# Four pre-activation conv layers on eight images: fewer resident raw units, the next image's routing head inside the diagonal layer, four result buffers

**Profiler page.** One profiled execution on the slowest core, in us unless ns is written; L12 is line 12 of the kernel. 1 busy time (PEld: TensorE's weight loads), 2 busy tenths in 40 slices (PEclk: granted clock), 3 DMA queues, 4 the chain that ended last, 5 costly groups with the idle time before them and its releaser, 6 DMA issues.

```text
span 3332.9 us, 123262 instructions
## 1 busy us (share of the span) xinstructions
PE 2807.2 (84%) x51470; PEld 1329.2 (40%) x51470; DVE 1463.7 (44%) x2600; ACT 1149.2 (34%) x1099; POOL 681.8 (20%) x2122
## 2 busy tenths in 40 slices
PE   2999859998699986999769997699976999769997
PEld 1355323463244532344323543245632445224453
DVE  6453444434444344443444434444343443444431
ACT  1333323333333333333333333333332333323334
POOL 2221212212122121221212212122121221212211
PEclk9999989998899988999989999899988999989998
DMA  8775587755877558775677756876577764776645
GB/s 296 197 200 153 212 278 196 199 156 214 272 196 194 160 227 263 197 193 150 257 244 195 188 146 275 241 196 181 136 292 227 194 184 133 306 219 185 170 123 204
DMA packets 115304, 687.57 MB, mean 206 GB/s; under 512 B 30976, under 2 KB 31616, under 8 KB 34048
## 3 DMA queue, kind: packets, MB, share of 16 engines
q0 software_dynamic: 56320, 339.54, 33.9%
q1 hardware_dynamic: 58368, 339.46, 33.2%
HBM read 137.01 MB, written 134.49 MB: 81 GB/s over the span
## 4 chain that ended last, share of the span: by engine, by line
PE 80%; DMA 7%; issue 6%; DVE 4%; POOL 1%; ACT 1%; DVEq 0%; POOLq 0%; ACTq 0%
PE psum L818 66%; PE psum L847 13%; DMA image<-x 5%; DMA image<-image 3%; DVE stats L613 1%; DVE early_agg L617 1%; ACT image L507 1%; PE psum L864 0%; DVE stats L602 0%; DVE agg L642 0%; PE psum L945 0%; POOL image L403 0%; POOL root L362 0%; POOL image L445 0%; DVE agg L617 0%
## 5 line engine op out<-in xcount | busy, mean ns | idle before, releaser
L818 PE MATMUL psum<-image,square_w 64*32 64x512 f32 x40960 | 2254.0, 598 | 124.0 <-issue 72.8
L818 PEld LDWEIGHTS psum<-image,square_w 64*32 64x32 f32 x40960 | 1097.0, 107 | 1245.9 <-issue 1223.3
L507 ACT ACTIVATE image<-psum,square_offset 128x1024 f32<-128x1024 f32 x768 | 856.1, 1116 | 1637.1 <-PE psum L818 1418.5
L612 DVE BATCH_NORM_STATS2 stats<-image 128x6 f32<-128x512 f32 x768 | 533.4, 695 | 1273.3 <-ACT image L507 1272.4
L847 PE MATMUL psum<-image,diagonal_w 64*32 64x512 f32 x8192 | 496.9, 627 | 106.2 <-issue 76.9
L613 DVE BATCH_NORM_STATS2 stats<-image 128x6 f32<-128x512 f32 x768 | 519.5, 676 | 0.0
L403 POOL DMA_DIRECT2D image<-image x360 | 177.0, 492 | 1533.2 <-PE psum L818 943.2
L602 DVE BATCH_NORM_STATS2 stats<-image 128x6 f32<-128x512 f32 x512 | 314.2, 679 | 297.3 <-DMA image<-x 283.5
L523 ACT ACTIVATE stage<-psum,offset 128x1024 f32<-128x1024 f32 x232 | 251.2, 1112 | 366.7 <-DMA out<-stage 150.8
L847 PEld LDWEIGHTS psum<-image,diagonal_w 64*32 64x32 f32 x8192 | 170.5, 111 | 406.7 <-issue 405.7
L405 POOL DMA_DIRECT2D image<-image x360 | 176.5, 490 | 5.3 <-issue 2.0
(11 more groups left out here) (79 smaller groups left out, 466.7 us busy)
## 6 DMA issues: line engine op xcount, KB each, us to landing
image<-image SPq DMA_DIRECT2D x752, 259.0 KB, 5.1
image<-image POOLq DMA_DIRECT2D x744, 259.0 KB, 5.2
image<-x POOLq DMA_DIRECT2D x128, 1036.0 KB, 14.5
out<-stage SPq DMA_DIRECT2D x128, 1024.0 KB, 12.2
image<-image SPq DMA_DIRECT2D x16, 194.2 KB, 3.7
image<-image POOLq DMA_DIRECT2D x16, 194.2 KB, 8.0
image<-image POOLq DMA_DIRECT2D x32, 64.8 KB, 7.3
image<-image SPq DMA_DIRECT2D x16, 64.8 KB, 3.3
```

Of the source, the lines that this page charges most:

```text
L507: nc.scalar.activation(image[:, u, 2 * m:2 * m + 2, at:at + W], psum[:, n % 4, :, :], ACT.Identity, bias=square_offset[:, :], scale=1.0).t ...
L612: nc.vector.bn_stats(stats[:, u, 2 * m, :], image[:, u, 2 * m, at:at + W])
L818: last = nc.tensor.matmul(psum[Q * cg:Q * cg + Q, n % 4, h, :], *p[t], start=(t == 0), stop=(t == taps(layer) - 1), tile_position=(SIDE * ...
```

**Old kernel.**

| | before |
|---|---|
| time, median of 3 runs | 3332.78 us (3331.75 to 3339.37) |
| the profiled execution, its own time | 3334.63 us |
| its span | 3332.9 us, clock 0.934 |
| TensorE matmul busy | 2807.2 us (84%) |
| VectorE / ScalarE / GpSimd busy | 44% / 34% / 20% |
| DMA | 687.57 MB, mean 206 GB/s |

**Task.**

```python
def _gn(v, G=8, eps=1e-5):      # mean and variance over 2 channels x 512 x 512
    ...
x = x + _L0_conv_ref(_gn(x), w_experts, bias, fc_w, fc_b)  # 3x3, reflect padding, weights mixed by softmax(pooled @ fc_w.T + fc_b)
x = x + _L1_conv_ref(_gn(x), weight)                       # 3x3, circular
x = x + _L2_conv_ref(_gn(x), weight)                       # 3x3, circular
x = x + _L3_conv_ref(_gn(x), filter_w)                     # 5 taps on the diagonal, zero padding 2
```

**Modification.** The image buffer has 25 slots, and the three result buffers become four slots of it. Units 10 to 15 of the next image, and unit 4, are read during layer 2 into result slots for their statistics only ("peeked"). Units 10 to 15 are read again during units 0 to 5 of layer 0, and unit 4 in the diagonal layer. Units 5 and 3 are loaded after layers 0 and 1, units 0, 1, 2 after layer 2, units 6 to 9 and 4 in the diagonal layer. The four TensorE steps of the head move from behind the diagonal layer to behind its halves 21, 23, 25 and 29; the first shifted rows are copied from turn 11 on, and the capture follows the last store. The weights of layer 0 use a mean and statistics of their own (`raw_mean`, `raw_stats`), and the waits for all 16 reflected units become waits for the ones used.

```diff
-AHEAD = 5
-SHIFTED = 2
-SLOTS = 22
+SLOTS = 25
+RAW_SLOTS = (16, 17, 18, 19, 8, 21, 15, 14, 13, 12, 16, 17, 18, 19, 20, 21)
+FIRST_SLOTS = (9, 10, 11, 9, 10, 11, 9, 10, 11, 9, 10, 11, 13, 14, 15)
...
-RING_SLOTS = (17, 18, 16)
-CAPTURE_SLOTS = (21, 19, 21)
-STAGES = 3
+RING_SLOTS = (16, 17, 18)
+CAPTURE_SLOTS = (23, 19, 20)
+STAGE_SLOTS = (22, 23, 24, 20)
+STAGES = len(STAGE_SLOTS)
+LATE = 10
+PEEKED = (10, 11, 12, 13, 14, 15, 4)
+PEEK_AT = (0, 1, 2, 6, 7, 8, 11)
+PEEKS = 3
+RESIDENT = (5, 3, 0, 1, 2, 6, 7, 8, 9)
...
+MEAN_AFTER, VARIANCE_AFTER, LOGITS_AFTER, FLAT_AFTER = 21, 23, 25, 29
...
 sync and gpsimd, first_rows
-                    level = sp.to_reg(following * (LAYERS * HALVES) - HALVES + (2 * ORDER.index(u + 1) + 2))
+                    level = sp.to_reg(following * (LAYERS * HALVES) - HALVES + (2 * ORDER.index(FIRST_SLOTS[u] - 1) + 2))
...
 sync, stores
                 for turn in range(UNITS):
-                    if turn == UNITS - 1:
+                    if turn == 11:
                         with sp.If(img < N_IMG - 1):
                             first_rows(img + 1)
                     store(img, turn)
...
+                with sp.If(img < N_IMG - 1):
+                    first_capture(img + 1)
...
 gpsimd
+            def peek_next(img, j):
+
+                following = ...
+                if j >= PEEKS:
+                    level = pool.to_reg(raw_stats_level(img + 1, j - PEEKS + 1))
+                    pool.wait_ge(filled, 1)
+                    pool.wait_ge(raw_stats_done, level)
+                pool.dma_start(slot_run(peek_slot(j)), dram_unit(x, following, PEEKED[j])).then_inc(peeked[j], DMA)
+
+            def load_late(img, u):
+
+                if u == LATE:
...
+                    pool.wait_ge(capture_lower, level)
...
+                    pool.wait_ge(capture_upper, level)
+                if u == 14:
+                    with pool.If(img > 0):
+                        level = pool.to_reg(img * (out_uses(3) * DMA))
+                        pool.wait_ge(filled, 1)
+                        pool.wait_ge(x_out[3], level)
+                pool.dma_start(slot_run(native(0, u)), dram_unit(x, img, u)).then_inc(raw_in[u], DMA)
...
+                        if layer == 0 and u < UNITS - LATE:
+                            load_late(img, LATE + u)
+                        if layer == 0 and 3 <= u < 3 + UNITS - LATE:
+                            reflect_raw(img, LATE + u - 3)
+                        if layer == 2 and u in PEEK_AT:
+                            with pool.If(img < N_IMG - 1):
+                                peek_next(img, PEEK_AT.index(u))
                     with pool.If(img < N_IMG - 1):
-                        if layer == 0:
-                            load_after(img, 15, 0, HALVES - 1)
-                        if layer == 1:
-                            load_after(img, 14, 1, HALVES - 1)
+                        for u in ((5,), (3,), (0, 1, 2))[layer]:
+                            load_after(img, u, layer, HALVES - 1)
...
                 with pool.If(img < N_IMG - 1):
-                    for u in (13, 12, 11):
-                        load_after(img, u, LAST - 1, HALVES - 1)
+                    for u in range(4):
+                        reflect_raw(img + 1, u)
                     level = pool.to_reg(img + 1)
                     pool.wait_ge(filled, 1)
                     pool.wait_ge(edge_conv, level)
-                    for u in range(10, -1, -1):
-                        load_after(img, u, LAST, 2 * ORDER.index(u + AHEAD - 1) + 1)
-                        reflect_next(img, u + 5)
-                    for u in range(4, -1, -1):
-                        reflect_next(img, u)
+                    for u in (6, 7, 8, 9, 4):
+                        load_after(img, u, LAST, 2 * ORDER.index(native(0, u) - 1) + 1)
                 inverse_root(layer_level(img + 1, 0))
                 with pool.If(img < N_IMG - 1):
                     first_rows(img + 1)
+                    for u in range(4, LATE):
+                        reflect_raw(img + 1, u)
+                    first_capture(img + 1)
...
 vector
+                    if layer == 2 and n - 6 in [2 * u for u in PEEK_AT]:
+                        with dve.If(img < N_IMG - 1):
+                            peek_statistics(img, PEEK_AT.index((n - 6) // 2))
...
-                    for u in range(UNITS - 1, -1, -1):
+                    for u in RESIDENT:
...
 tensor
-                    level = pe.to_reg(img * UNITS + (u + 1 if layer else UNITS))
+                    level = pe.to_reg(img * UNITS + (u + 1))
...
-                raw_mean(img + 1)
-                variance(img + 1)
-                routing_logits(img + 1)
-                level = pe.to_reg(layer_level(img + 1, 0))
-                pe.wait_ge(filled, 1)
-                pe.wait_ge(weights_done, level)
-                flat_square(0)
+                    if n == MEAN_AFTER:
+                        raw_group_mean(img + 1)
+                    if n == VARIANCE_AFTER:
+                        variance(img + 1)
+                    if n == LOGITS_AFTER:
+                        routing_logits(img + 1)
+                    if n == FLAT_AFTER:
...
+                        flat_square(0)
```

More of the change, by code:

```diff
@@ L63, in build @@
         image = sb("image", [P, SLOTS, K, WP])
-        stage = sb("stage", [P, STAGES, K, W])
         edge_all = sb("edge_all", [P, EDGE_COLS])
@@ L80, in build @@
         stats = sb("stats", [P, UNITS, K, 6])
+        raw_stats = sb("raw_stats", [P, UNITS, K, 6])
+        raw_mean = sb("raw_mean", [P, 1])
         agg = sb("agg", [P, 2])
@@ L111, in build @@
         raw_in = [sem(f"raw_in{u}") for u in range(UNITS)]
+        peeked = [sem(f"peeked{v}") for v in PEEKED]
+        raw_stats_done = sem("raw_stats_done")
         x_out = [sem(f"x_out{k}") for k in range(STAGES)]
@@ L173, in native @@
         def native(layer, u):
-            return u + AHEAD if layer == 0 else u
+            return RAW_SLOTS[u] if layer == 0 else u
         def shifted(layer, u):
@@ L178, in shifted @@
                 return CAPTURE_SLOTS[layer]
-            return u + SHIFTED if layer == 0 else RING_SLOTS[u % RING]
+            return FIRST_SLOTS[u] if layer == 0 else RING_SLOTS[u % RING]
         def buffer_dmas(b):
@@ L216, in slot_run, with stage_rows, peek_slot, raw_stats_level @@
             return image[:, slot, :, :].rearrange("p k w -> p (k w)")
+        def stage_rows(turn):
+            return slot_run(STAGE_SLOTS[turn % STAGES])[:, 0:K * W]
+        def peek_slot(j):
+            return STAGE_SLOTS[j % PEEKS]
+        def raw_stats_level(c, units):
+            return c * UNITS + units
         def rows_of(slot, first, n, k=0, rows=K):
@@ L232, in next_rows @@
                     sp.wait_ge(conv_done, level)
[L233 to L240, removed]
+                level = sp.to_reg(img * UNITS + (u + 2))
                 sp.wait_ge(filled, 1)
@@ L254, in first_rows, with first_capture @@
                     next_rows(following, 0, u)
+            def first_capture(following):
+                level = sp.to_reg(following * (out_uses(1) * DMA))
+                sp.wait_ge(filled, 1)
+                sp.wait_ge(x_out[1], level)
                 capture(following, 0)
             def capture(img, layer):
-                if layer > 0:
-                    level = sp.to_reg(conv_level(img, layer - 1, HALVES - 1 if layer == 2 else 2 * 14 + 1))
+                if layer == 1:
+                    level = sp.to_reg(conv_level(img, 0, 2 * 13 + 1))
                     sp.wait_ge(filled, 1)
                     sp.wait_ge(conv_done, level)
-                level = sp.to_reg(img * UNITS + (1 if layer else UNITS))
+                level = sp.to_reg(img * UNITS + 1)
                 sp.wait_ge(filled, 1)
@@ L283, in store @@
                 sp.dma_start(dram_unit(out, img, ORDER[turn]),
-                             stage[:, turn % STAGES, :, :].rearrange("p k w -> p (k w)")).then_inc(x_out[turn % STAGES], DMA)
+                             stage_rows(turn)).then_inc(x_out[turn % STAGES], DMA)
             def store_edges(img):
@@ L367, in load_next @@
                 pool.dma_start(slot_run(native(0, u)), dram_unit(x, following, u)).then_inc(raw_in[u], DMA)
+            def peek_next(img, j):
+                following = nc.s_assert_within(img + 1, 1, N_IMG - 1, skip_runtime_bounds_check_because="only images before the last come here")
+                if j >= PEEKS:
[5 more added lines that the diff above has]
+                if u == LATE:
+                    level = pool.to_reg(capture_level(img, 0, 0))
+                    pool.wait_ge(filled, 1)
+                    pool.wait_ge(capture_lower, level)
+                    level = pool.to_reg(capture_level(img, 0, 1))
+                    pool.wait_ge(filled, 1)
+                    pool.wait_ge(capture_upper, level)
+                if u == 14:
+                    with pool.If(img > 0):
```

(91 more changed lines are left out.)

13 lines of the change are left out of this document (8 added, 5 removed).

**Outcome.** New time over old: 1.0085, so slower.

The change takes 3362.43 us (median, 3359.80 to 3364.92) against 3332.30 us before: ratio 1.0085, 95% interval 1.0068 to 1.0103. It is slower by about 30 us, 0.9%. The profiled execution has a span of 3358.3 us against 3332.9 us, 25.4 us more.

What follows compares the result with a forecast made beforehand. It took the 27.6 us gap between images and full DMA engines in the diagonal layer as bounds. 25 + 2.6 + 7 - 4 = 30.6 us for each of seven image changes, 214 us, gave 3119 us, between 3070 and 3190.

Steps and rivals of the forecast that it cites:

- the price of the six extra loads in layer 0: Layer 0: six loads add 2.4 us each to 4.0 us of DMA work per 5.25 us unit; 4 us charged.
- Between images: Gap between images, 27.6 us without convolution: the head leaves it, some 2.5 us stay for the last eviction, 25 us less.
- The slow matmuls after the gap: First 48 matmuls after the gap take 108 ns each against 55 ns in the first image; 2.6 us saved.
- In the diagonal layer: Second half of the diagonal layer: nine raw loads fewer save 7 us of about 11 us of waits.
- the mean behind half 21: Diagonal layer: this mean needs unit 9 loaded and counted by then, called close; 7 of about 11 us counted as saved.
- Those in layer 2 fit: Layer 2: of seven extra loads an image, those outside layer 0 fit there; nothing charged.
- Start and last image stay: Start of the run and last image: no change in time; only seven changes of images gain.
- The stated way to end slower: Layer 0: shifted rows queue behind raw loads, 2.5 us on each of 16 units, about 3400 us; slower had chance 0.05.

**Why the prediction was wrong: reloads in layer 0 priced at 4 us, measured at 25 us.**

**Main cause of the measured time.** The change reads six raw units again in each layer 0. There they share full DMA engines with the shifted rows, the rows land in 10.8 to 14.4 us (medians of the two issuing engines) where TensorE needs them after 10.5 us, and layer 0 takes 109.4 us instead of 84.7 us, in the mean of all eight images: 197 us, nearly all of the 208 us won at the change of images and in the diagonal layer. Layer 2, which lost 28 us to the other early loads, and a start 12 us later make it a loss. With the reloads cut to a quarter of their bytes in seven images, and the same transfers and waits, layer 0 fell to 85.5 us in those and the kernel to 3194.65 us, against 3362.43 us with the change and 3332 us before; TensorE's waits for shifted rows fell from 119.6 us to 16.9 us in the whole run.

**The step that failed** was the price of the six extra loads in layer 0. The prediction took 4.0 us of DMA work for a unit's shifted rows, added 2.4 us for a load, compared that with the unit's 5.25 us, let the rows that are copied three units ahead absorb a part of the backlog, and charged 4 us an image. It was 24.7 us. Of the 243 us between the forecast and the result, 169 us are this term (197 us where 28 were charged). Three things in it were off.

- The 2.4 us came from a stretch of the diagonal layer where only loads and stores run, all over 128 partitions, at 422 GB/s. (It is 2.5 us: the profile counts 1024 bytes as a KB, so a unit of 1036 KB is 1.06 MB.) In layer 0 with the reloads the engines are full at 226 to 232 GB/s. In a run of these transfers alone, without convolutions, a unit's shifted rows took 4.6 us and rows with a load 8.0 us, not 4.0 and 6.4 us; in the kernel a unit took 9.9 us through the stalls. The 1.9 us between 8.0 and 9.9 us stay open.
- The lead didn't absorb it. A copy may take only two units, 10.5 us, before TensorE waits, and in layer 0 of image 1 the waits recur at each of six units, 1.9 to 6.6 us. Some units after a wait also run at a lower granted clock (0.76 to 0.78) and take 6.8 to 7.1 us instead of 5.39 us. The prediction had no term for that, and it is a third of the loss: of the 24.7 us an image, 7.9 us are matmuls that run longer.
- The cost falls on eight images, since image 1 reloads too. The prediction counted seven.

**Between images**, it expected 25 us less, with 2.5 us left. Measured 19.3 us less, with 7.9 us left in the mean: the head did leave the gap, but at the first change of images ScalarE waits 9.9 us for a result slot. SyncE issues that slot's store behind its copies of the first shifted rows, and the store shares full DMA engines with them; no run separates the two. The mechanism held, and the size was three quarters.

**The slow matmuls after the gap**, counted as 2.6 us to be won an image, were worth less than 1 us: layer 0 of images 2 to 8 before the change averaged 84.8 us against 84.0 us in image 1. Image 1, from which the fast rate of 55 ns was taken, begins from idle as well, and its first 48 matmuls took 4.1 us. Nor were they won: with the short gap of the change the first 48 of images 2 to 8 still took 4.1 to 5.4 us.

**In the diagonal layer** 7 us were expected and 10.5 us an image came (562.3 to 489.0 us over images 1 to 7). The prediction counted nine raw loads fewer there; it is six, from fourteen to eight, since units 0, 1 and 2 are still loaded at its start. That the gain is larger all the same is not explained: no run separates the fewer loads from the fourth result buffer. The worry that the mean behind half 21 would wait for its last load didn't come true: it follows the convolution without an idle time.

**"Those in layer 2 fit"** was wrong by 28 us, 4 us in each of the seven images that have these loads (the eighth took 112.5 us, as before). With these loads quartered too, layer 2 fell from 115 to 117 us to 112 us. The DMA share there was 0.51 in the mean before, but the loads come in groups, and for some 25 us at a group of three the engines are full.

**"Start and last image stay"** was wrong by 12 us at the start, and for the last image too, whose layer 0 took 106.3 us instead of 84.9 us. At the start the first shifted rows now run between the raw loads and slow them, and the head needs all loads. With the rows held back until the last load had landed, the first convolution came at 63.45 us instead of 74.60 us.

**The stated way to end slower**, shifted rows that come late behind raw loads through layer 0, is near to what happened: 1.5 us a unit in the mean of 16 instead of the 2.5 us it assumed, at six units and not at all, and with the diagonal layer's gain kept. Its own sum was off too: 40 us are 12 us more than the 27.6 us given back, not 10, which makes 3420 us. The slower outcome had a chance of 0.05. Most of the loss is bytes, not a place in a queue: issued by ScalarE instead of GpSimd, the same reloads still cost 18 of the 25 us an image, with 102.4 us for layer 0 and 3301.95 us in all.

**What to carry to other kernels.**

Price a transfer by the rate of the stretch it is moved into, at full share, and not by the rate of the stretch it comes from: a load that costs 2.5 us at 422 GB/s made layer 0 4.1 us longer (24.7 us for six) beside copies between 32-partition slices. Here a mean DMA share of 0.76, in a stage that needs each copy within two units, did not have room for six loads at one per unit, and the bytes moved there cost nearly what the serial chain had cost elsewhere. Add what TensorE loses after each wait by the lower clock. Two things were not tried: to leave the reloads in the diagonal layer, where bytes move at 422 GB/s but the engines are full as well, and to widen the narrow copies first.

**What the runs showed of the hardware.**

- Copies between slices of 32 partitions, two from SyncE and two from GpSimd a unit, kept the share of the DMA engines at 1.00 with 253 GB/s. The same bytes as 128-partition copies gave 410 GB/s, and loads from HBM 424 GB/s. The Trainium skill's "SBUF — State Buffer", section "Door 1: The DMA port swizzle", states that a transfer's bandwidth depends on how many of 16 ports its partitions reach, 8 for partitions 0 to 31 or 0 to 63 and 16 for all 128. The direction agrees; ports themselves are in no row of these runs.
- 128-partition copies and loads together ran at 415 GB/s, about the rate of each alone (410 and 424 GB/s); 32-partition copies and loads ran at 281 GB/s from GpSimd's queue and 236 GB/s from ScalarE's, and in layer 0 of the kernel it was the other way (232 GB/s with GpSimd's loads and 258 GB/s with ScalarE's).
- The granted clock was 0.86 to 0.89 of full speed (2.4 GHz) in the part of layer 0 where TensorE waited 1.9 to 6.6 us before each unit, and 0.98 in the unbroken stretch behind it. Single units after such a wait had 0.76, 0.78 or 1.00, so a part of them ran at the lower level, 1.2 GHz: 96 matmuls took 7.08, 6.84 or 5.39 us.
